# Places of sorted edges from matmuls over block masks instead of a running sum per block

**Profiler page.** One profiled execution on the slowest core, in us unless ns is written; L12 is line 12 of the kernel. 1 busy time (PEld: TensorE's weight loads), 2 busy tenths in 40 slices (PEclk: granted clock), 3 DMA queues, 4 the chain that ended last, 5 costly groups with the idle time before them and its releaser, 6 DMA issues. The chain is left out here.

```text
span 2234.9 us, 27232 instructions
## 1 busy us (share of the span) xinstructions
PE 1573.9 (70%) x6303; PEld 838.9 (38%) x6303; DVE 1518.3 (68%) x4295; ACT 721.1 (32%) x2020; POOL 1056.0 (47%) x1037
## 2 busy tenths in 40 slices
PE   2363887444477777766565557888747499999997
PEld 2351332110022222223222224444436266666665
DVE  8978999899988888877665656555457144444444
ACT  1243998000077777720000001111036122222221
POOL 2001000777777766667777777777705311111111
PEclk8677999555599999975555556766555599999999
DMA  4117000333333322463333334444745512222310
GB/s 141 38 57 299 12 0 0 97 92 90 90 99 104 97 81 78 79 99 98 104 106 101 103 104 130 127 126 121 94 110 202 163 48 87 94 92 95 96 49 5
DMA packets 89940, 212.70 MB, mean 95 GB/s; under 512 B 20882, under 2 KB 50104, under 8 KB 86848
## 3 DMA queue, kind: packets, MB, share of 16 engines
q0 software_dynamic: 52656, 140.17, 23.9%
q1 hardware_dynamic: 35496, 70.56, 9.4%
q10 hardware_dynamic: 1680, 0.67, 0.1%
HBM read 166.08 MB, written 49.89 MB: 97 GB/s over the span
## 5 line engine op out<-in xcount | busy, mean ns | idle before, releaser
L398 POOL DMA_INDIRECT G<-xn_parts,idx x448 | 455.0, 1016 | 339.6 <-DVE srcl L876 165.1
L804 DVE TENSOR_TENSOR XA<-XA,bank 128x257 f32 x896 | 375.3, 419 | 333.6 <-PE bank L587 302.0
L479 ACT ACTIVATE LV<-LH,v 125x128 f16<-125x128 f16 x1490 | 449.5, 387 | 340.4 <-DVE LH L1003 309.3
L398 POOL DMA_INDIRECT w<-xn_parts,idx x448 | 459.2, 1025 | 136.5 <-issue 136.5
L566 PE MATMUL bank<-HT,LV 125*128 125x496 f16 (+1 forms) x1600 | 401.4, 359 | 141.9 <-ACT LV L479 66.8
L586 PE MATMUL bank<-G,S 128*128 128x257 f16 x448 | 159.1, 355 | 199.2 <-DMA G<-xn_parts,idx 166.5
L1520 POOL DMA_INDIRECT out<-ob,tok x64 | 66.7, 1042 | 402.3 <-DVE ob L1506 399.6
L586 PE MATMUL bank<-w,S 128*128 128x257 f16 x448 | 158.8, 355 | 135.1 <-DMA w<-xn_parts,idx 118.7
L566 PEld LDWEIGHTS bank<-HT,LV 125*128 125x128 f16 x1600 | 117.6, 98 | 361.4 <-ACT LV L479 187.1
L1444 PE MATMUL bank<-w,ht 128*117 128x256 f32 (+1 forms) x1024 | 223.7, 379 | 0.0
L1433 PE MATMUL bank<-xt,w 128*128 128x468 f32 (+1 forms) x512 | 215.6, 580 | 0.8 <-ACT xt L1458 0.8
(11 more groups left out here) (223 smaller groups left out, 2073.9 us busy)
## 6 DMA issues: line engine op xcount, KB each, us to landing
w<-f SPq DMA_DIRECT2D x16, 1024.0 KB, 7.4
expert_rows<-G SPq DMA_DIRECT2D x7, 2048.0 KB, 19.4
xb<-expert_rows SPq DMA_DIRECT2D x8, 1028.0 KB, 11.9
xb<-expert_rows SPq DMA_DIRECT2D x8, 939.7 KB
G<-xn_parts,idx POOLq DMA_INDIRECT x448, 2.8
w<-xn_parts,idx POOLq DMA_INDIRECT x448, 2.8
XA<-x SPq DMA_DIRECT2D x6, 1024.0 KB, 5.6
xn_parts<-G POOLq DMA_DIRECT2D x12, 512.0 KB, 3.7
```

What stands on the lines that cost most here:

```text
L398: pool.indirect_dma_start(g[:, o:o + 2 * D], None, tab, bass.IndirectOffsetOnAxis(ap=idx[:, t:t + 1], axis=0)).then_inc(s_g[t % RING], 16)
L479: ins = act.activation(LV[0:EP, (2 * q + n) * P:(2 * q + n + 1) * P], LH[0:EP, q * P:(q + 1) * P], ACT.Copy, scale=v[0:EP, ds(col, 1)])
L804: v.tensor_tensor(XA[:, ds(o, AGW)], XA[:, ds(o, AGW)], psA[t % AR][:, 0:AGW], ALU.add).then_inc(s_ev, 1)
```

**Starting point.**

| | value |
|---|---|
| profiled execution | 2236.5 us, span 2234.9 us |
| PE busy | 1573.9 us (70%), 6303 matmuls |
| DVE (VectorE) busy | 1518.3 us (68%), 4295 instructions |
| ACT busy | 721.1 us (32%) |
| POOL (GpSimd) busy | 1056.0 us (47%) |
| granted TensorE clock, mean | 0.765 |

**Task.**

```python
xn   = layernorm(x)                                   # (6250, 256)
agg  = segment_sum(xn[dst], src)                      # 100000 edges
mean = agg / maximum(count, 1)
gnn  = xn @ W1.T + b1 + mean @ W2.T + b2
k, v = headnorm(xn) * kw + kb, headnorm(xn) * vw + vb # 8 heads of 32
mix  = q @ (k.T @ v / N) + xn                         # q = xn
x    = x + gnn + mix
e    = argmax(softmax(layernorm(x) @ gate_w + gate_b))
x    = x + nan_to_num(prob * (relu(h @ f1[e] + fb1[e]) @ f2[e] + fb2[e]))   # capacity 977 rows per expert
```

**Patch.** Masks of a block are made without a count. A matmul over a block's mask with a one in the column of that block adds the mask up over partitions into that block's row of one bank (each row twice, from 0 and from 64, since the later rows are kept as a remainder in bf16), for all 49 blocks in turn. One running sum over the columns of that bank then gives all the places at which a block's edges of a column begin. For each block two matmuls put into a bank the strict triangle times its mask plus the begin of block and column, and VectorE copies this from PSUM under the mask. Both matmuls of a block wait for its mask, and the copy for them; the ring has two banks in the first chunk and four in the second. The steps of the first chunk are put among the pairs of layer norm blocks, on TensorE between the table's groups. Tile counts are rounded to 8 instead of 16 (400 to 392, 496 to 488), and the costs in `SIDE` are set anew.

```diff
-        tiles = -(-tiles // GR) * GR
+        tiles = -(-tiles // SB) * SB
+RB0, RB1 = 2, 4
+SROWS = 64 + NB
+COUNTS = (25, 24)
+RANKS = (12, 12, 12, 13)
-    costs = [800] * NB + [9000] + [2300] * (NB + 2) + [700] * 5 + ([1070] + [350] * (LB - 1)) * (COLS1 // LB) + [3000]
+    costs = [430] * NB + [8000] + [1100] * (NB + RB1) + [700] * 5 + ([1070] + [350] * (LB - 1)) * (COLS1 // LB) + [3000]
...
 TensorE
+        def counted(c, b, pp):
+            cols = CHUNKS[c][1]
+            m = 2 * c * NB + b
+            pe.wait_ge(s_mk, m + 1)
+            pe.matmul(pp[0:SROWS, 0:cols], to_row[0:EP, NB - 1 - b:NB - 1 - b + SROWS], masked(c, m), start=(b == 0),
+                      stop=(b == NB - 1)).then_inc(s_mu, 1)
+        def ranked(c, b, ring):
+            cols = CHUNKS[c][1]
+            m = (2 * c + 1) * NB + b
...
+            pe.wait_ge(s_mk, m + 1)
+            if b >= len(ring):
+                pe.wait_ge(s_cp, c * NB + b - len(ring) + 1)
+            out = ring[b % len(ring)][0:EP, 0:cols]
+            pe.matmul(out, before[0:EP, 0:EP], masked(c, m), start=True, stop=False)
+            pe.matmul(out, of_row[0:SROWS, b:b + 1].to_broadcast([SROWS, EP]), begin16[0:SROWS, 0:cols],
+                      start=False, stop=True).then_inc(s_mu, 1)
+        def first_chunk(i, part):
+            if i < len(COUNTS):
+                b0, n = sum(COUNTS[:i]), COUNTS[i]
+                for b in range(b0 + n * part // 4, b0 + n * min(part + 1, 4) // 4):
+                    counted(0, b, psP)
+                if i == len(COUNTS) - 1 and part == 4:
+                    place(0, psQ)
+            else:
+                b0, n = sum(RANKS[:i - len(COUNTS)]), RANKS[i - len(COUNTS)]
+                for b in range(b0 + n * part // 5, b0 + n * (part + 1) // 5):
+                    ranked(0, b, (psP, psQ))
+        for i in range(n):
+            table_of(i, lambda part: first_chunk(i, part))
...
         for t in range(T0):
             sum_tile(t)
+            if t <= PLACE_AT:
+                for k in range(side_by(t - 2, 0, NB), side_by(t - 1 if t < PLACE_AT else T0, 0, NB)):
+                    counted(1, k, psV[0])
             if t == PLACE_AT:
+                place(1, psV[1])
+            for k in range(side_by(t - 2, RANK, NB), side_by(t - 1, RANK, NB)):
+                ranked(1, k, (psV[0], psV[1], psG[0], psG[1]))
...
 VectorE
+        def mask_of(c, m, b):
+            c0, cols = CHUNKS[c][0:2]
+            if m >= B7:
+                v.wait_ge(s_mu, m - B7 + 1)
+            v.tensor_scalar(masked(c, m), blk[0:EP, c0:c0 + cols], iota_b[0:EP, b:b + 1], None,
+                            ALU.is_equal).then_inc(s_mk, 1)
+        def rank(c, r, ring):
+            cols, n = CHUNKS[c][1], len(ring)
+            m = (2 * c + 1) * NB + r
+            if r < NB:
+                if r >= B7:
+                    v.wait_ge(s_cp, c * NB + r - B7 + 1)
+                mask_of(c, m, r)
+            if r >= n:
+                b = r - n
+                v.wait_ge(s_mu, m - n + 1)
+                if b:
+                    v.wait_ge(s_cp, c * NB + b)
+                v.copy_predicated(pos[0:EP, 0:cols], masked(c, m - n).bitcast(U16),
+                                  ring[b % n][0:EP, 0:cols]).then_inc(s_cp, 1)
...
-        def rank(i):
-                    step(v.tensor_tensor_scan(cum[0:EP, q * WMAX:q * WMAX + COLS0], onesw[0:EP, 0:COLS0],
-                                              mask[0:EP, j * WMAX:j * WMAX + COLS0], n7[0:EP, j:j + 1], ALU.mult, ALU.add))
...
-        with v.Fori(0, first) as i:
-            rank(i)
-            pair(i + 1, True)
...
+        for i in range(PAIRS):
+            if i:
+                pair(i, True)
+            if i < len(COUNTS):
+                for b in range(sum(COUNTS[:i]), sum(COUNTS[:i + 1])):
+                    mask_of(0, b, b)
...
+                if i == len(COUNTS) - 1:
+                    place(0, psP, psQ)
+            else:
+                j = i - len(COUNTS)
+                for r in range(sum(RANKS[:j]), sum(RANKS[:j + 1])):
+                    rank(0, r, (psP, psQ))
+        for r in range(NB, NB + RB0):
+            rank(0, r, (psP, psQ))
         last()
```

More of the change, by code:

```diff
@@ L81 @@
 OWN0 = KV_AT
-assert len(CHUNKS) == 2 and OWN0 + NB // LD + 1 <= CHUNKS[1][3] // GR and NB % LD == 1 and COLS1 % LB == 0
+assert len(CHUNKS) == 2 and OWN0 * GR + 4 * NB < CHUNKS[1][3] and NB % LD == 1 and COLS1 % LB == 0
+RB0, RB1 = 2, 4
+SROWS = 64 + NB
+PAIRS = NB // (2 * LD)
+COUNTS = (25, 24)
+RANKS = (12, 12, 12, 13)
+assert sum(COUNTS) == NB and sum(RANKS) == NB and len(COUNTS + RANKS) == PAIRS
 def side_plan():
@@ L89, in side_plan @@
     rank = place + 1
-    split = rank + NB + 2
+    split = rank + NB + RB1
     sort = split + 5
     decode = sort + COLS1
-    costs = [800] * NB + [9000] + [2300] * (NB + 2) + [700] * 5 + ([1070] + [350] * (LB - 1)) * (COLS1 // LB) + [3000]
+    costs = [430] * NB + [8000] + [1100] * (NB + RB1) + [700] * 5 + ([1070] + [350] * (LB - 1)) * (COLS1 // LB) + [3000]
     assert len(costs) == decode + 1
@@ L101, in side_plan, with side_by @@
     assert done[-1] == len(costs)
-    return done, place, sort, decode
-SIDE, PLACE, SORT, DECODE = side_plan()
+    assert all(b - a < RB1 for a, b in zip(done, done[1:]) if rank <= a < split)
+    return done, place, rank, sort, decode
+SIDE, PLACE, RANK, SORT, DECODE = side_plan()
 PLACE_AT = next(t for t in range(T0) if SIDE[t] > PLACE)
 DECODE_AT = next(t for t in range(T0) if SIDE[t] > DECODE)
+def side_by(t, first, n):
+    return n if t >= T0 else min(max(SIDE[t] - first, 0), n) if t >= 0 else 0
 def columns_by(t):
@@ L236, in edges @@
     TB = G[:, 0:2 * LD * 2 * D]
-    b7 = sb("b7", [P, B7], F32)
-    n7 = sb("n7", [P, B7], F32)
     mask = sb("mask", [P, B7 * WMAX], BF16)
@@ L259, in edges @@
     tli = cum[:, WMAX:2 * WMAX].bitcast(I32)
[L260 to L264, removed]
+    mi = sb("mi", [P, NB], I32)
+    to_row = sb("to_row", [P, SROWS + NB - 1], BF16)
+    of_row = sb("of_row", [P, NB], BF16)
+    before = sb("before", [P, P], BF16)
+    ends = sb("ends", [P, SROWS], F16)
+    mc16 = sb("mc16", [P, 2], F16)
+    begins = cum[:, 0:WMAX]
+    summed = cum[:, WMAX:2 * WMAX]
+    begin16 = cum[:, 2 * WMAX:2 * WMAX + WMAX // 2].bitcast(BF16)
     mcol = sb("mcol", [P, 4], F32)
@@ L298, in edges @@
     s_tbc = sem("parts_read")
-    s_cnt, s_pre, s_mc, s_ec, s_ge, s_bk = (sem(n) for n in (
-        "bucket_counts", "bucket_prefix", "tile_counts", "tile_ends", "tiles_past_ends", "tile_buckets"))
+    s_mk, s_mu, s_bg, s_cp = sem("masks_made"), sem("masks_multiplied"), sem("begins_ready"), sem("places_copied")
+    s_mc, s_ec, s_ge, s_bk = (sem(n) for n in ("tile_counts", "tile_ends", "tiles_past_ends", "tile_buckets"))
     s_lh, s_lv, s_ht, s_col, s_sx, s_dec = (sem(n) for n in (
@@ L322, in edges, with masked @@
     block = ctx.enter_context(nc.Block())
+    def masked(c, m):
+        return mask[0:EP, m % B7 * WMAX:m % B7 * WMAX + CHUNKS[c][1]]
     def slot(t):
@@ L536, in table, with table_of @@
             ins.then_inc(s_tm, 1)
-        def table_of(i):
+        def table_of(i, between):
             turn(4 * i, 8 * i, 2)
             for g in range(4 * i, 4 * i + 4):
+                between(g % 4)
                 if g < 4 * i + 3:
@@ L544, in table_of, with place @@
                 table(g, 2)
-        def place(c, pp, pq):
+            between(4)
+        def counted(c, b, pp):
[4 more added lines that the diff above has]
+                      stop=(b == NB - 1)).then_inc(s_mu, 1)
+        def place(c, pq):
             tiles = CHUNKS[c][3]
[L548 to L552, removed]
             pe.wait_ge(s_mc, c + 1)
-            pe.matmul(pq[0:NB, 0:1], upinc[0:NB, 0:NB], mcol[0:NB, 0:1], start=True, stop=True).then_inc(s_ec, 1)
+            pe.matmul(pq[0:SROWS, 0:1], ends[0:NB, :], mc16[0:NB, 0:1], start=True, stop=True).then_inc(s_ec, 1)
             pe.wait_ge(s_ge, c + 1)
             pe.matmul(pq[0:1, 0:tiles], ones16[0:NB, 0:1], ge[0:NB, 0:tiles], start=True, stop=True).then_inc(s_bk, 1)
-            pe.wait_ge(s_pl, c + 1)
+        def ranked(c, b, ring):
+            cols = CHUNKS[c][1]
+            m = (2 * c + 1) * NB + b
+            if b == 0:
+                pe.wait_ge(s_bg, c + 1)
+                pe.wait_ge(s_pl, c + 1)
+            pe.wait_ge(s_mk, m + 1)
[5 more added lines that the diff above has]
+                      start=False, stop=True).then_inc(s_mu, 1)
         def clear(c):
@@ L593, in _ @@
         ins.then_inc(s_w2n, 1)
[L594 to L598, removed]
+        def first_chunk(i, part):
[9 more added lines that the diff above has]
+                    ranked(0, b, (psP, psQ))
+        n = PAIRS
+        for i in range(n):
+            table_of(i, lambda part: first_chunk(i, part))
         turn(4 * n, NB - 1, 1)
@@ L613, in _ @@
             sum_tile(t)
-            if t == PLACE_AT:
-                pe.wait_ge(s_dec, 1)
-                place(1, psV[0], psV[1])
```

(94 more changed lines are left out.)

**Outcome.** New time over old: 0.9632, so faster.

The changed kernel takes 2156.29 us (median of four runs, 2154.07 to 2158.49) against 2238.74 us before: ratio 0.9632, 95% interval 0.9616 to 0.9649, 82 us less. The profiled execution has a span of 2152.4 us, against 2234.9 us.

A forecast was written before the change was run, and what follows sets the result against it. The prediction took VectorE to set the pace while the first chunk's tiles run, with GpSimd's gathers as floor. Its terms, 66 + 15 + 10 + 3 = 94 us off 2238, gave 2144; it predicted 2145 us, 2110 to 2185 in eight cases of ten.

The forecast's parts named there:

- the first chunk's tiles: From first gather to second chunk's gathers: 66 us less, 60 from VectorE's lost work and 6 from eight tiles fewer.
- the first sort: The sort ahead of the first chunk's gathers: narrower masks give 2 or 3 us, counted as 3.
- the first stage: Layer norm, table and first places, first 204 us: VectorE loses 45.4 us of sums and about 12 of counting; 15 show.
- the second chunk's tiles: Tiles of the second chunk: they go at 1.28 us each, and eight fewer give 10 us.
- the relief: While the first chunk's tiles run: VectorE loses about 75 us of work, of which 60 us were counted as time.
- The forecast's floor: First chunk's tiles: they can't come faster than GpSimd's gathers, 99 in 109.94 us.
- TensorE's idle half: First chunk's tiles: TensorE, busy 61.52 of 140 us at the lower clock, has room for the added matmuls.
- the re-spread: First chunk's tiles: eight tiles fewer, with their side work spread anew, give 6 us.
- The dearest work: First chunk's tiles: VectorE's 49 running sums for the second chunk, 56.1 us, go away; masked copies stay at about 31.

**Why the prediction was right, and where its terms were off.**

The time was forecast at 2145 us and came at 2156.29 us: 94 us off forecast by the sum, 82 us measured. The direction and the largest term's place were right; three terms were mis-sized, and the largest one for a reason that it did not see. That the total came so near is partly luck: the first chunk's tiles were put 23 us too high and the first sort 6 us, the first stage 15 us too low.

**The main cause of the 82 us.** The first chunk's tiles became 42.6 us shorter, since VectorE no longer makes the second chunk's 49 running sums between them and the side work is packed anew into the room. The layer norm's stage became 29.8 us shorter, 14 us by the order of VectorE's work and 11 us by the 49 running sums that it lost there. Rounding the tile counts to 8 shortens the second chunk's tiles by about 10 of the 11.2 us measured; the first sort loses 3.3 us and the rest wins 2.1. The 42.6 us need two parts of the change at once. With the places by TensorE but the old pace of the side work, that stage is 15.5 us shorter than before (583.3 to 567.8); with the new pace but the running sums kept, it is 16.3 us longer (599.6); with both it is 540.7.

**The tiles of the first chunk: 66 us forecast, 42.6 measured.** The step was: VectorE sets the pace from the first gather to the second sort, it loses about 75 us there, and 60 of them come back. VectorE was near its limit: it was busy 201.33 of 218.40 us and waited 2.9 us for TensorE from 410 to 610 us (of the 75.0 us of such waits that the forecast set against the relief, 53.5 lie in the sort's stretch behind that). But the pace was that of GpSimd's gathers, which followed each other every 1.42 us while TensorE waited 115.6 us for their rows. The forecast's floor, 99 gathers in 109.94 us busy or 1.11 us each, left out the 0.30 us between two of them; 99 gathers in 140 us are 1.41 us, which was the pace of the tiles already. With the places by TensorE a gather comes every 1.30 us, so that of the 219.8 us for 152 tiles some 22 us could be won at the old pace (an estimate from these rows: 219.8 less 152 times 1.30).

The work that VectorE lost is 65 us from the first gather to the second chunk's list (510.50 to 445.26 us busy), six adds among them. Not even the 22 us came at the old pace, but 7 us in the places' stretch. What failed here is the step from work to time. It took the added matmuls as filling TensorE's idle half, but they come with a wait in each direction. In the changed kernel with the old pace, per block and two tiles, the trace shows one round of 2.9 us (start, duration, engine, instruction, idle before and its cause):

```profile
474.48 0.41 DVE L872 TENSOR_TENSOR XA<-XA,bank 128x257 f32 x1
...
475.73 0.15 PEld L626 LDWEIGHTS bank<-G,S 128*128 128x128 f16 x1
475.94 0.42 PE L626 MATMUL bank<-G,S 128*128 128x257 f16 x1
475.94 0.15 PEld L627 LDWEIGHTS bank<-G,S 128*128 128x128 f16 x1
476.15 0.42 PE L627 MATMUL bank<-G,S 128*128 128x256 f16 x1
476.28 0.42 DVE L872 TENSOR_TENSOR XA<-XA,bank 128x257 f32 x1 [1.39 <-PE bank L627]
...
476.62 0.33 DVE L883 TENSOR_SCALAR mask<-blk,iota_b 125x448 bf16<-125x448 bf16 x1
476.87 0.64 DVE L930 COPY_PREDICATED pos<-mask,bank 125x448 f32<-125x448 uint16 x1
477.62 0.18 PEld L595 LDWEIGHTS bank<-mask,before 125*125 125x125 bf16 x1 [1.53 <-DVE mask L883]
477.65 0.60 PE L595 MATMUL bank<-mask,before 125*125 125x448 bf16 x1 [1.08 <-DVE pos L930]
...
478.05 0.58 PE L596 MATMUL bank<-cum,of_row 113*125 113x448 bf16 x1
```

VectorE's add at 476.28 us had waited 1.39 us for the tile's sum. Only then does VectorE make the mask and copy an older block, and TensorE, idle for 1.08 us, needs both: the mask to multiply, and the copy because it frees the bank of the ring. (The ring has four banks, but the copy that frees one stands in the same step as the mask that will fill it, so the ring gives no slack.) TensorE's next tile queues behind the two matmuls, and the next add behind that. With the old pace this kept the stretch at 1.41 us per tile, against 1.45 before, with VectorE idle a third of the time (140.07 of 212.70 us busy). Two kernels show that it is this round: with running sums put back ahead of the copies, inside the round, the stretch grew by 47.8 us although VectorE had 73 us idle; with the matmuls one tile later in TensorE's order it shrank by 9.6 us, and TensorE's longest waits were then for gathered rows.

**What the new pace does.** With a lower cost set for the places, they are packed between 99 tiles instead of 152, and the sort's columns are spread over 258 tiles instead of 214. A tile of the sort's stretch costs 1.57 us with fewer columns each, against 1.70 before; the places' tiles cost 1.37 us. With the running sums still on VectorE the same packing makes a places' tile cost 1.85 us, since VectorE is full (98.80 of 100 us busy from 465 to 565 us) and TensorE waits 97.2 us for its adds, and the kernel loses 18 us. So the new pace pays because the work is gone. The prediction saw the re-spread only as 6 us for eight tiles fewer; it was 27. With the new pace TensorE's granted clock in the places' stretch is also higher (0.77 against 0.55 at the old pace), and no run separates what that gave of the 27 us.

**The first stage: 15 us forecast, 29.8 measured.** The step was that VectorE already waited 18.7 of 30 us for the chain of layer norm, ScalarE and table, so that little of its relief would show. For the sums this was right: 49 running sums of 352 columns, put back there in the changed kernel, cost 11 of their 43 us in that stage (about 16 us in the whole kernel's time). But the stretch from 150 to 180 us did not stand for the stage: from 30 to 150 us VectorE was busy 110.31 of 120 us. What the step missed above all is that VectorE had two of seven groups of running sums left when that chain ended, 23 us from 180.1 to 202.8 us that nothing covered. Putting them ahead of the closing step, in the kernel before and without any other change, starts the sort 14 us earlier. With 14 us by order (in the kernel before) and 11 us by the sums (in the changed one), 5 us are left, which no run took apart; that the masks without counts gave them is a guess.

**The second chunk's tiles: 10 us forecast, 11.2 measured.** The tiles go at 1.28 us in both kernels (78 gathers in 100 us in the stretch below, as before), and eight are fewer: 8 x 1.28 = 10.2 us. In the traces of other kernels here the stage took 654.8 and 661.2 us with 496 tiles and 646.1 to 651.2 us with 488, so the stage varies by 5 to 7 us for other reasons, and that 11.2 comes so near to 10.2 is partly luck.

```profile
1100.00:1200.00 100.00, 58.86 (x215) 26.93 (x216) 59.47 (x121) 5.11 (x10) 76.55 (x78) 0.50 0.36 102
```

**The first sort: 3 us less forecast, 3.3 us more measured.** The masks are narrower as forecast, but that gave nothing: they took 317 ns with 392 columns and 314 with 400. A small copy of VectorE took 3.55 us at the sort's start (below), which is the whole loss; with this copy and 400 columns, in the kernel before with only the order changed, the stage took 189.9 us, and 189.8 in the changed kernel.

**The dearest work was named rightly.** Per added column the running sum takes 2.2 ns (938 ns at 352 columns, 1146 at 448) and the masked copy 1.0 ns (550 and 645). The Trainium skill, page "DVE: opcode table, instruction layouts, handler registers and perf-mode slots", section "Datapath and trigger behaviour", says that the built-in running sum goes at half throughput; the traces agree, by these two slopes, the one twice the other.

**What to carry to other kernels.**

Work that moves from a full engine to an idle one brings a wait each way for every piece. Lay out in which step each side waits for the other before counting the relief: a ring whose bank is freed in the same step that fills the next one gives no slack, and one step more of distance does. When the work of a paced list changes, set the list's costs anew and measure both halves: here neither the relief (15.5 us) nor the pace (16.3 us longer) gave what both gave together (42.6 us). Look also for an engine that issues without a break while another waits for what it brings: it sets the pace, though its busy time alone (1.12 us per gather) doesn't show it and another engine is busier. And look at what a serial engine still has to do when the chain that it waited for has ended; 14 us were to be had by moving lines.

**What the runs showed of the hardware that was not expected.**

A copy of 16 columns, 0.17 us otherwise, took 3.55 us while GpSimd cleared a buffer. Timeline of the changed kernel:

```profile
175.36 0.17 DVE L992 COPY here<-v 125x16 f32 x1
175.46 3.55 DVE L993 COPY here<-tf 125x16 f32 x1
175.48 3.51 POOL L408 MEMSET G<- 128x4096 f32 x1 [1.49 <-DMA xn_parts<-G]
```

The kernel before with only the order changed shows the same (3.58 us beside a clearing of 3.51 us), and in the kernel before, where the clearing ran beside running sums and masked copies (182.50 to 186.01 us), none of them grew: 0.94 us a sum, as elsewhere. So it depends on which instruction of VectorE meets the clearing. The Trainium skill, page "SBUF — State Buffer", section "Who interferes with whom", says that copies, casts and operations with a scalar can take a pair of ports that VectorE shares with GpSimd, and that the loser is then blocked for the whole instruction; the 3.55 us beside a clearing of 3.51 us agree.

A gather of GpSimd was longer beside a masked copy of VectorE that read SBUF, and not beside one that read PSUM. In the places' stretch of the kernel before, 42 gathers that ran beside a masked copy took 1.28 us in the mean (up to 1.78), and 81 that ran beside neither such a copy nor the making of one-hots 0.95 us (at most 0.96). With the places by TensorE and the old pace, 38 gathers beside a masked copy, now out of PSUM, took 0.95 us (at most 0.95). Gathers beside the making of one-hots `S` were long in both, 1.35 and 1.17 us. So the gathers came faster after the change, most likely since the copies no longer read SBUF; no run changed the source alone. The kernel before, then the changed kernel with the old pace:

```profile
503.28 1.27 POOL L398 DMA_INDIRECT w<-xn_parts,idx  x1 [0.30 <-issue]
503.71 0.63 DVE L995 COPY_PREDICATED pos<-mask,cum 125x448 f32<-125x448 uint16 x1
```

```profile
473.91 0.95 POOL L419 DMA_INDIRECT G<-xn_parts,idx  x1 [0.30 <-PE bank L627]
473.94 0.65 DVE L930 COPY_PREDICATED pos<-mask,bank 125x448 f32<-125x448 uint16 x1
```

TensorE's granted clock in the places' stretch rose from 0.50, the lower level of 1.2 GHz throughout, to 0.77, between that and the full 2.4 GHz. TensorE was busy 93.64 of 218.40 us there before and 89.28 of 134.90 us after; with the same matmuls at the old pace it was 0.55 with 135.37 of 212.70 us busy. Where the clock was high, the matmuls of a tile were shorter, the second one 0.27 us instead of 0.42 us (the changed kernel):

```profile
425.59 0.42 PE L627 MATMUL bank<-w,S 128*128 128x256 f16 x1
...
430.29 0.27 PE L627 MATMUL bank<-G,S 128*128 128x256 f16 x1
```
